# Bias network of a deformable attention: TensorE does the third layer of the preceding step ahead of the first layer of a later one

### What does this kernel compute?

```python
pos = grid_q[:, :, None, :] - grid_kv[:, None, :, :]
bias = jnp.sign(pos) * jnp.log1p(jnp.abs(pos))
bias = jax.nn.relu(bias @ cpb_w1 + cpb_b1)      # 2 -> 128
bias = jax.nn.relu(bias @ cpb_w2 + cpb_b2)      # 128 -> 128
bias = (bias @ cpb_w3 + cpb_b3)                 # 128 -> 1
sim = jnp.einsum('bhid,bhjd->bhij', qh, kh) + bias
attn = jax.nn.softmax(sim, axis=-1)
out = jnp.einsum('bhij,bhjd->bhid', attn, vh)
```

### What was edited?

In TensorE's order, `first(s + 2)` moves from ahead of `seed(r)` and `third(s - 1)` to behind them. No other engine's order, no buffer and no wait is changed.

```diff
                         second(s, 1)
                         if r > 0 and m == VALUES:
                             values(r)
-                        if s + 2 < ALL_STEPS:
-                            first(s + 2)
                         if m == 1:
                             seed(r)
                         if s > 0:
                             third(s - 1)
+                        if s + 2 < ALL_STEPS:
+                            first(s + 2)
                     third(ALL_STEPS - 1)
```

### What does the profiler show before the change?

One profiled execution on the slowest core, in us unless ns is written; L12 is line 12 of the kernel. 1 busy time (PEld: TensorE's weight loads), 2 busy tenths in 40 slices (PEclk: granted clock), 3 DMA queues, 4 the chain that ended last, 5 costly groups with the idle time before them and its releaser, 6 DMA issues. The chain is left out here.

```text
span 3394.5 us, 51075 instructions
## 1 busy us (share of the span) xinstructions
PE 3316.9 (98%) x18742; PEld 2017.3 (59%) x18742; DVE 2537.3 (75%) x3117; ACT 2130.9 (63%) x2820; POOL 744.0 (22%) x691
## 2 busy tenths in 40 slices
PE   6999999999999999999999999999999999999999
PEld 3555555555555555555555555554688866674676
DVE  6788888888888888888888888887533345663664
ACT  5677777777777777777777777775222224551553
POOL 1222222222222222222222222222011102230232
PEclk8999999999999999999999999999999999999999
DMA  2000000000000000000000000000100001001010
GB/s 83 6 2 1 2 1 1 2 1 2 2 1 2 1 2 2 1 2 1 2 2 1 2 1 2 1 1 20 68 25 25 13 15 23 20 20 44 20 38 26
DMA packets 24948, 40.90 MB, mean 12 GB/s; under 512 B 12048, under 2 KB 16656, under 8 KB 23696
## 3 DMA queue, kind: packets, MB, share of 16 engines
q1 hardware_dynamic: 24720, 37.80, 3.9%
HBM read 20.62 MB, written 4.59 MB: 7 GB/s over the span
## 5 line engine op out<-in xcount | busy, mean ns | idle before, releaser
L768 DVE SCALAR_TENSOR_TENSOR h1l<-p,h1h 128x1024 fp32r<-128x1024 f32 x1024 | 1205.9, 1219 | 268.7 <-ACT h1h L697 268.0
L697 ACT ACTIVATE h1h<-p 128x1024 fp32r<-128x1024 f32 x1024 | 995.0, 1024 | 496.2 <-PE p L603 496.1
L849 POOL TENSOR_TENSOR xr<-col_x,col_y 128x512 bf16<-128x512 bf16 x512 | 533.3, 1042 | 1780.8 <-PE p L603 1703.6
L615 PE MATMUL ring<-h1h,w2h 128*128 128x512 f32 x2048 | 862.3, 421 | 0.4 <-ACT h L703 0.4
L617 PE MATMUL ring<-h1h,w2l 128*128 128x512 f32 x2048 | 802.1, 392 | 0.0
L616 PE MATMUL ring<-h1l,w2h 128*128 128x512 f32 x2048 | 801.0, 391 | 0.0
L776 DVE TENSOR_SCALAR h<-ring,small 128x512 f32<-128x512 f32 x1024 | 718.9, 743 | 28.5 <-PE ring L617 28.5
L703 ACT ACTIVATE h<-ring,small 128x512 f32<-128x512 f32 x1024 | 704.1, 689 | 20.9 <-PE ring L617 18.0
L615 PEld LDWEIGHTS ring<-h1h,w2h 128*128 128x128 f32 x2048 | 384.1, 188 | 493.0 <-issue 428.3
L627 PE MATMUL sim<-h,small 128*32 128x512 f32 x4096 | 545.5, 605 | 0.0
L617 PEld LDWEIGHTS ring<-h1h,w2l 128*128 128x128 f32 x2048 | 385.0, 188 | 88.8
(11 more groups left out here) (179 smaller groups left out, 2742.4 us busy)
## 6 DMA issues: line engine op xcount, KB each, us to landing
raw<-in_w SPq DMA_DIRECT2D x16, 512.0 KB, 4.5
xs<-in_x SPq DMA_DIRECT2D x4, 1024.0 KB, 9.1
qhl<-qlo SPq DMA_DIRECT2D x16, 256.0 KB, 4.0
khh<-khh SPq DMA_DIRECT2D x16, 256.0 KB, 4.5
kll<-kll SPq DMA_DIRECT2D x16, 256.0 KB, 5.0
out<-xs SPq DMA_DIRECT2D x16, 256.0 KB, 2.0
ao<-in_qkw SPq DMA_DIRECT2D x1, 2048.0 KB, 8.4
ow<-in_ow SPq DMA_DIRECT2D x1, 1024.0 KB, 14.3
```

The source lines that it names most:

```text
L615: nc.tensor.matmul(o, w2h[:, :], h1h[:, u, cols], start=True, stop=False)
L697: nc.scalar.activation(h1h[:, 2 * (s % 2) + jb, :], p1[:, jb, :], ACT.Relu).then_inc(hi_done, 1)
L768: nc.vector.scalar_tensor_tensor(out=h1l[:, u, :], in0=p1[:, jb, :], scalar=0.0, in1=h1h[:, u, :].bitcast(fp32), op0=ALU.max, op1=ALU.subt ...
L849: nc.gpsimd.tensor_tensor(xr[:, s % 2, :, :], col_x[:, r % 2, m, :][:, None, :].to_broadcast([P, HH // 2, WW]), col_y[:, r % 2, m, :][:, : ...
```

### How fast was the old version?

| what | value |
|---|---|
| time, median of 3 (lowest, highest) | 3395.33 us (3393.43, 3396.55) |
| profiled execution, its own time | 3396.34 us |
| profiled execution, span | 3394.5 us |
| mean granted clock of TensorE | 0.992 |
| TensorE matmul busy | 3316.9 us, 98% |
| VectorE busy | 2537.3 us, 75% |
| ScalarE busy | 2130.9 us, 63% |
| GpSimd busy | 744.0 us, 22% |
| first layer's matmuls (L603), first to last start | 95.9 to 2338.7 us |

### What did the forecast say?

TensorE bounded the kernel before at 4.27 us a step; after, a loop through ScalarE's relu sets 4.91, adding 328 us over 512 steps, softmax about nil: 3395 + 328 = about 3720 us, range 3665 to 3765.

### Did it help?

New time over old: 1.0985, so slower.

| what | before | after |
|---|---|---|
| time, median of 5 | 3396.55 us | 3731.06 us |
| lowest, highest | 3393.43, 3397.64 | 3728.11, 3732.01 |
| ratio to before, 95% interval | | 1.0985 [1.0974, 1.0997] |
| profiled execution, its own time | 3396.34 us | 3732.01 us |
| profiled execution, span | 3394.5 us | 3730.2 us |

The account below looks back on a forecast made before the run.

Parts of the forecast that it names:

- a bank that comes free too late: Second layer's fourth half waits for the bank ScalarE's first relu frees; step 4.91 us for 4.27, 328 us over 512 steps.
- The strongest way out that the forecast saw: The relu is early enough after all, the step stays at TensorE's 4.27 us, 3395 us; chance of same time 0.06.
- Two terms of the sum: In the loop, the second layer's fourth half starts 3.14 us behind the first layer and takes 0.78 us.
- VectorE's loop: From first layer to VectorE's last remainder: 0.45 + 1.06 + 2.36 = 3.87 us, claimed to stay under the step's loop.
- The term put at nil: Softmax ring entries in 16 units: waits differ by under 1 us, TensorE's extra work partly fills idle time; about nil.

### Why was the prediction right?

The forecast was 3720 us (3665 to 3765), and the changed kernel took 3731.06 us against 3396.55 us. It rested on one mechanism, a bank that comes free too late, with a few terms. The mechanism is what the runs show; that the number came within 11 us is partly luck, as below.

**Main cause: the bank of the ring.** TensorE's first layer now starts behind the third layer, about 1 us later, and ScalarE has its order fixed: two rounding copies of the first layer, then the relu that frees the bank for the fourth half of the next matmuls of the second layer. The forecast said that this relu had 0.4 us to spare and would now come too late (by the trace before it had 0.49), so the loop first layer, copies, relu, fourth half, third layer sets a step of 4.91 us in place of 4.27. The trace shows 4.90 us, with the fourth half waiting for that relu (510 waits and 186.2 us of idle time in that group of matmuls, where it was 0.4). Moving just that relu ahead of the second rounding copy, with TensorE's order left as changed, took the wait away (14.1 us of idle time left) and brought the kernel from 3731 to 3493 us, a step of 4.37. That is the shown cause of most of the loss: 238 us came back, and 4.90 - 4.27 = 0.63 us in 512 steps is 323 of the 334.5 us. The strongest way out that the forecast saw, that the relu is early enough after all as the second layer slides too, did not come: without the wait the fourth half would have started 2.50 us behind the first layer (0.23 behind the third half's last matmul at 1506.43), and the relu ends at 2.97.

That nothing overtakes the waiting half is in the trace too: the third layer starts only behind it, at 1508.06, and the first layer behind that, though the third layer's inputs were long there. The Trainium skill, TensorE: Matmul & The Clock Gate, The mechanism, states that matmuls keep their order strictly, and that what is pulled ahead of running matmuls is weight loads. The trace agrees on the matmuls; the weight load of the waiting half was not pulled ahead here either, but started with its matmul at 1507.17, after 0.78 us without a weight load.

**Two terms of the sum were off and cancelled.** The forecast had the fourth half starting 3.14 us behind the first layer, and lasting 0.78 us. Measured: 3.01 us (1504.16 to 1507.17) and 0.89 (1507.17 to 1508.06). The first was too long as it took ScalarE's operations end to end, 2.40 us to the end of the copies and 0.69 for the relu; the relu starts at 2.27 and takes 0.70, so it ends at 2.97. The second was too short as a row of matmuls that resumes after a wait has its second start 0.34 us behind the first (1507.17 to 1507.51), where in an unbroken row it is 0.23; the forecast had counted that only for changes of layer. Together they are 3.90 us for 3.92, and that is luck.

**That VectorE's loop stays below was right.** The forecast had it end 3.87 us behind the first layer, and it ended at 3.85. Its remainders end 1.05 us ahead of the first layer that needs them. A kernel that made them end later still, relative to the first layer, ran faster, so they are not the cause. (The 1.06 and 2.36 us of that sum stand in the trace before, but not in the rows that the forecast gives for them.)

**The term put at nil was the one that missed.** The forecast took the steps with softmax and seed work as about nil, and came out at 328 us for 334.5: 5 us too many for the ordinary steps, which cost 323, and nothing for these, which cost the other 11.5. From the first to the last seed, fifteen units, a unit grew from 140.4 to 161.4 us (starts at 110.1 and 2215.7 us before, 111.2 and 2532.0 after): 21.0 us, of which 32 steps of 0.63 are 20.2. The starts of the first layer tell where the rest is (means over the units from the second on). The seed's step and the next one took 10.03 us together before and 11.84 after, 0.5 more than two ordinary steps lose: the first layer now stands behind the seed, which itself waits for a copy by ScalarE. The step that turns the softmax back and the next one, which multiplies by the values, took 10.40 and 12.33 us, 0.7 more than two ordinary steps lose. Three further steps between them took 13.30 and 14.72 us, 0.5 less than three ordinary ones lose: TensorE had waited there for VectorE's remainder before (30 short waits), and the longer loop has no such waits. With the first layer kept in its old place in the seed's step alone, the kernel took 3712.78 us, 18 us less, and the seed's pair of steps 10.75 us: about half of these 1.1 us a unit is what the seed's step had lost beyond an ordinary one, the other half is the ordinary loss of one step.

**What stays open.** With both edits, the late first layer and the early relu, the kernel is still 98 us slower than before. The ordinary step accounts for 51 of it (0.10 us in 512 steps). The other 47 lie nearly all in the same two pairs of steps: the seed's pair takes 11.66 us there for 10.03, and the pair that turns back and multiplies by the values 12.51 for 10.40. The waits of TensorE in these steps of that kernel (who waits, for whom: us in total, times, longest; L665 are the products with the values, L637 the seed) say for what:

```profile
PE ring L665 <- DVE h L777: 25.4, 15, 1.7
...
PE sim L637 <- ACT sims L710: 12.3, 15, 0.8
```

The products with the values wait for VectorE's relu, which frees their bank of the ring (25.4 us, where it was 4.8 before the change), and the seed for ScalarE's copy of the sums (12.3 us, where there was no such wait). By these waits the larger part is VectorE's, not a copy by ScalarE; no run changes one of them alone. A half delay of the first layer was meant to test how the loss depends on the delay; cut in two, the third layer took twice its time, so this was not shown. The bank itself wasn't taken away either: a ring of four was not tried.

### What carries over to other kernels?

Before moving work in one engine's fixed order, write down for each buffer how long ahead of its need it is freed: here 0.49 us of slack in a ring of three banks met 1.00 us of delay, and the 0.51 us above it, with some 0.1 us for the interrupted row of matmuls, were paid in each of 512 steps. A bottleneck at 98% busy says that it seldom waits, not that its order is free: reordering the same work made a loop through ScalarE the limit. Nor does it say that nothing is lost: with the third layer cut in two TensorE was 98% busy as well, and the kernel took 3883 us. And an order on one engine fits an order on the other: TensorE's changed alone cost 9.9%, ScalarE's alone (the early relu) 15.5%, both together 2.9%.

### What did the runs show of the hardware?

Half of this third layer costs as much as the whole. Its four products, each with all 128 inputs and 32 outputs, write to four different groups of 32 partitions of the sums, and all take 0.99 us together; two of them by themselves, with a first layer in between, take 0.99 us as well. Split so, the layer cost twice its time, a step 5.24 us for 4.27, and the kernel 3883.36 us. The Trainium skill, TensorE: Matmul & The Clock Gate, Part 3: Packing small matmuls, states that matmuls on different tiles of the array can run at the same time. This run agrees: the profile shows eight matmul records for the undivided layer, 605 ns each in the mean, that take 1.06 us all together, and the price went by how often a batch was issued, not by how many products were in it.

A row of matmuls that resumes after a wait pays about 0.11 us once: the second start comes 0.34 us behind the first instead of 0.23, with the granted clock at 1.00 in that stretch. The same 0.34 us is seen where the second layer starts behind another one, behind the third (1501.12 to 1501.46 before the change) and behind the first (1504.48 to 1504.82 after it).

From the end of a remainder on VectorE to the start of the first layer that waited for it, 0.14 us passed (1508.77 to 1508.91, in the kernel with ScalarE's new order and TensorE's old one).
